# A mixture of experts after cross attention: two of four chunks of tokens sorted by expert, two left dense

## The chip, the cores and the metric

The kernel runs on one core of one Trainium2 chip. The metric is the device time of one execution in microseconds (us). A core has five engines that run beside each other and meet at semaphores: TensorE (PE, with its weight loads as PEld), VectorE (DVE), ScalarE (ACT), GpSimd (POOL) and SyncE (SP), which issues most of the DMAs. Each engine takes its instructions in the order in which the kernel writes them.

## The reference, cut to what matters

2048 tokens of width 128 (32 sequences of 64) go through one cross-attention layer with 8 heads and its own feed-forward part, and then through a mixture of experts. All of it is float32.

```python
x = x + xattn(layernorm(x), ctx, ctx, ...)          # attention, layernorm, relu FFN, layernorm
h = layernorm(x)
logits = h @ router_w.T                              # 16 experts in 4 groups of 4
scores = sigmoid(logits); s = scores + bias
# the 2 best groups by the sum of their 2 best s, then the 4 best experts within them
combine = 2.5 * scores[top4] / sum(scores[top4])     # a (token, expert) matrix, 4 of 16 non-zero
y = silu(h @ gate_w[e]) * (h @ up_w[e]) @ down_w[e]  # for each expert e, 128 x 128 each
routed = sum over e of combine[:, e] * y[e]
shared = silu(h @ sh_gate) * (h @ sh_up) @ sh_down   # two more experts that every token uses
x = x + routed + shared
```

## The kernel before

The 2048 tokens are 16 tiles of 128 (NT), in four chunks of four tiles (CH, TPC; CW = 512 tokens). Attention goes tile by tile (scores, mask, maximum, exponent, turn, attend, project), the feed-forward part and the three layernorms after attention go chunk by chunk. A layernorm is `statistics` on DVE (L1031), `inverse_root` on POOL (L404) and `normalise` on ACT (L677) or DVE; the number in front says which norm: (1, c) the one after attention, (2, c) the one after the relu FFN, (3, c) the one ahead of the experts. The result of (3, c) is turned by PE (`turn_xm`), taken by ACT (`take_xm`), split into a float32r high part and a low part (`mT_high`, `mT_low`), and multiplied with the router's weights (`route`, DVE's `take_logits`). DVE then picks the experts for a batch of two chunks at a time (`bias_scores` to `combine`).

The experts are computed densely. Each of the 18 (two shared, 16 routed) runs over each chunk of 512 tokens: 72 steps, in the order of STEPS. One step is `up` on PE (L1635): six float32r matmuls of 512 columns, three for the gate and three for the up weights (high by high, high by low, low by high); `gate` on ACT (L768, silu); `gate_up` on DVE (L1230, product); for a routed expert `weigh` on POOL (L500), the product with the row of combine weights, which comes by a broadcast DMA from `comb_dram`; and `down` on PE (L1655), either one float32 matmul of 512 columns, which PE runs as two instructions, or, from step 36 on (`split`), three float32r ones, whose parts ACT and DVE make (`act_high`, `act_low`). `down` accumulates a chunk's result in one PSUM bank over all 18 experts. At the end it is turned back (`turn_out`), added to the residual (`add_out`) and stored.

The routed weights come in three loads of six experts into one staging room; `split_hi` on ACT and `split_lo` on POOL make their high and low parts, two experts at a time. SP's third load waits for the sixth `split_lo`, the second for the third.

The order of work on every engine is written out by hand, call by call, at the end of each engine's block. So an engine that comes to a call whose input is late stands still, whatever comes after it in its list. In the excerpt below PE's list begins at L1703, POOL's at L510, ACT's at L797 and DVE's at L1262.

## Time and profile before

| | |
|---|---|
| median of 3 runs | 295.86 us (295.64 to 297.14) |
| span of the profiled execution | 295.2 us; the median of the runs is 0.66 us above it |
| PE busy | 288.6 us, 98% of the span |
| DVE, ACT, POOL busy | 179.9, 160.9, 183.7 us |
| moved by DMA | 29.0 MB |

The page counts an engine as busy while it computes; waits and the issue of DMAs are not busy time. Matmuls are pipelined, so the length of one (0.40 us in the timeline) is longer than the distance to the next one; what PE needs for a group is read from the starts, or from the chain, which puts one behind the other.

### The profile page before, as it was taken

To read this page: it belongs to the slowest core of one execution; us is meant where nothing else is said; L and a number is where in the kernel's file an instruction comes from. 1 tells how busy PE (TensorE), PEld (TensorE's weight loads), DVE (VectorE), ACT (ScalarE), POOL (GpSimd) and SP (SyncE) were. 2 spreads that over 40 slices of the span, in tenths; PEclk is the share of its full clock that TensorE was granted. 3 is DMA by queue.
4 is the path that set the end of the run, shared out by engine and by line. 5 is a ranking of instruction groups with operands and counts; after the bars stand their busy time and mean duration, and the time that the engine had idled before them with its cause. 6 is when DMAs were issued, how large, how long until landed. Compare 5 with 4: busy or idle time off the path is not lost.

```text
span 295.2 us, 4566 instructions
## 1 busy us (share of the span) xinstructions
PE 288.6 (98%) x1458; PEld 211.3 (72%) x1458; DVE 179.9 (61%) x477; ACT 160.9 (54%) x297; POOL 183.7 (62%) x167
## 2 busy tenths in 40 slices
PE   7999999999999999999999999999999999999995
PEld 7564667756877678866766666757668888888884
DVE  0818854646865676777464347387855756566662
ACT  2555677577479566955634352744164555546451
POOL 2125777456747577262777778766606787878781
PEclk9999999999999999999999999999999999999999
DMA  5799800000030000300662323330027236324101
GB/s 188 260 263 249 286 6 1 0 2 0 3 107 0 3 1 2 107 0 10 246 244 80 142 74 120 120 118 2 0 74 278 85 142 211 108 111 143 71 2 71
DMA packets 9575, 29.01 MB, mean 98 GB/s; under 512 B 1232, under 2 KB 2256, under 8 KB 9424
## 3 DMA queue, kind: packets, MB, share of 16 engines
q1 hardware_dynamic: 8688, 27.15, 27.6%
q10 hardware_dynamic: 864, 1.57, 1.6%
q8 instruction: 12, 0.20, 0.3%
q14 instruction: 11, 0.09, 0.1%
HBM read 27.54 MB, written 1.18 MB: 97 GB/s over the span
## 4 chain that ended last, share of the span: by engine, by line
PE 87%; DVE 5%; issue 3%; DMA 2%; ACT 1%; POOL 1%; ACTq 0%; DVEq 0%; POOLq 0%
PE bank L1470 16%; PE bank L1471 15%; PE bank L1472 15%; PE bank L1553 10%; PE bank L1680 9%; PE bank L1541 6%; PE bank L1513 5%; PE bank L1522 3%; PE bank L1582 3%; PE bank L1575 3%; DMA w_in<-in_w_attn 2%; PE bank L1604 1%; PE bank L1595 1%; PE bank L1568 1%; PE bank L1686 1%
## 5 line engine op out<-in xcount | busy, mean ns | idle before, releaser
L507 POOL TENSOR_TENSOR k_T<-x_T,k_T 128x512 f32<-128x512 f32 x64 | 94.7, 1489 | 41.2 <-DVE x_T L1241 31.2
L772 ACT ACTIVATE x_T<-bank 128x512 f32<-128x512 f32 x72 | 42.7, 598 | 69.4 <-PE bank L1472 68.3
L1241 DVE TENSOR_TENSOR x_T<-bank,x_T 128x512 f32<-128x512 f32 x64 | 43.8, 689 | 50.6 <-ACT x_T L772 27.6
L1470 PE MATMUL bank<-mT_hi,we_hi 128*128 128x512 f32 x144 | 62.6, 435 | 0.1
L1471 PE MATMUL bank<-mT_lo,we_hi 128*128 128x512 f32 x144 | 56.9, 395 | 0.0
L1472 PE MATMUL bank<-mT_hi,we_lo 128*128 128x512 f32 x144 | 56.8, 395 | 0.0
L1680 PE MATMUL bank<-k_T,w_in 128*128 128x512 f32 x74 | 34.7, 594 | 0.0
L1470 PEld LDWEIGHTS bank<-mT_hi,we_hi 128*128 128x128 f32 x144 | 27.1, 188 | 9.7 <-issue 3.8
L1553 PEld LDWEIGHTS bank<-vo,o_T 128*128 128x128 f32 x256 | 30.2, 192 | 4.2 <-issue 3.0
L1471 PEld LDWEIGHTS bank<-mT_lo,we_hi 128*128 128x128 f32 x144 | 27.1, 188 | 8.2 <-issue 2.9
L1553 PE MATMUL bank<-vo,o_T 128*128 128x128 f32 x256 | 31.8, 278 | 0.0
L1472 PEld LDWEIGHTS bank<-mT_hi,we_lo 128*128 128x128 f32 x144 | 27.0, 188 | 6.5
L674 ACT COPY k_T<-bank 128x512 f32<-128x512 f32 x32 | 18.6, 590 | 15.6 <-PE bank L1472 14.8
L1246 DVE TENSOR_TENSOR act_lo<-k_T,act_hi 128x512 fp32r<-128x512 f32 x33 | 22.5, 682 | 1.6 <-ACT act_hi L781 1.6
L429 POOL TENSOR_TENSOR sc_m<-sc_m,nmax 128x512 f32<-128x512 f32 x16 | 17.0, 1067 | 9.2 <-DVE nmax L1092 9.2
L703 ACT COPY o_T<-bank 128x512 f32<-128x512 f32 x32 | 17.9, 589 | 8.1 <-PE bank L1541 8.1
L437 POOL TENSOR_TENSOR prob<-sc_m,rsum 128x512 f32<-128x512 f32 x16 | 16.7, 1046 | 8.5 <-DVE rsum L1099 4.4
L413 POOL TENSOR_TENSOR rstd<-var_eps,neg_half 128x4 f32<-128x4 f32 x12 | 12.4, 1031 | 14.9 <-DVE var_eps L1055 14.9
L1680 PEld LDWEIGHTS bank<-k_T,w_in 128*128 128x128 f32 x74 | 13.6, 190 | 10.9 <-issue 10.1
L1085 DVE SCALAR_TENSOR_TENSOR sc_m<-bank,rstd_in,mask_add 128x512 f32<-128x512 f32 x16 | 12.0, 749 | 14.3 <-PE bank L1513 6.3
L781 ACT CAST act_hi<-k_T 128x512 fp32r<-128x512 f32 x33 | 20.3, 614 | 0.3 <-DVE k_T L1241 0.3
L1541 PE MATMUL bank<-prob_T,ctx_all 64*128 64x256 f32 x64 | 18.1, 402 | 0.0
(131 smaller groups left out, 498.4 us busy)
## 6 DMA issues: line engine op xcount, KB each, us to landing
k_T<-comb_dram SPq DMA_DIRECT2D x32, 512.0 KB, 3.7
w_in<-in_w_gu SPq DMA_DIRECT2D x3, 768.0 KB, 4.6
w_in<-in_w_dn SPq DMA_DIRECT2D x1, 1152.0 KB, 19.0
w_in<-in_w_attn ACTq DMA_DIRECT2D x4, 256.0 KB, 5.5
w_in<-in_w_attn SPq DMA_DIRECT2D x2, 512.0 KB, 8.4
ctx_swap<-in_ctx_in SPq DMA_DIRECT2D x2, 384.0 KB, 15.7
out_x<-ctx_all SPq DMA_DIRECT2D x3, 256.0 KB, 4.7
x_all<-in_x SPq DMA_DIRECT2D x2, 256.0 KB, 6.9
```

Source lines behind the costliest of these rows:

```text
L507: pool.tensor_tensor(act[n % 4], s_u[n % 2], comb[u % RING][:, c % 2 * CW:(c % 2 + 1) * CW], ALU.mult).then_inc(weighed_ready, 1)
L674: a.copy(k_T[c % 2][:, :, h, :], key_bank[i][:].rearrange("p (b s) -> p b s", s=SEQ)).then_inc(key_free[i], 1)
L772: a.activation(silu[n % 2], h_bank[n % 2][:], ACT.Silu).then_inc(silu_ready, 1)
L781: a.copy(act_hi[n % LAG][:], act[n % 4]).then_inc(act_hi_ready, 1)
L1241: v.tensor_tensor(into, u_bank[n % 2][:], silu[n % 2], ALU.mult).then_inc(s_u_ready, 1)
L1246: v.tensor_tensor(act_lo[n % LAG][:], act[n % 4], act_hi[n % LAG][:].bitcast(F32), ALU.subtract).then_inc(act_lo_ready, 1)
L1470: pe.matmul(dst, w_hi, m_hi, start=start, stop=False)
L1471: pe.matmul(dst, w_hi, m_lo, start=False, stop=False)
L1472: return pe.matmul(dst, w_lo, m_hi, start=False, stop=stop)
L1541: last = pe.matmul(o_bank[j][:].rearrange("p (h b s) -> p h b s", b=2, s=SEQ)[:, :, s, :], held[rows, n, :], prob_T[n % 2][rows, :, s, :], ...
L1553: last = pe.matmul(av_bank[:, 0:P], o_T[n % 2][:, h % 2, h // 2, :], vo[:, h, :], start=(h == 0), stop=(h == NH - 1))
L1680: pe.matmul(acc[c][:], dn[:, e, :], act[n % 4], start=start, stop=stop).then_inc(down_full, 1)
```

## The change

Chunks 0 and 1 (1024 tokens, 4096 pairs of a token and one of its four experts) no longer go through the 16 routed experts densely. Every pair gets a slot in a table sorted by expert, in which each expert's rows begin at a multiple of 128. BLOCKS = 47 blocks of 128 slots hold every possible case; all 47 are computed, whatever the routing is, and slots that no pair uses hold zeros.

- DVE's `pick`, PE's `ranks` (nine small matmuls with a triangle and with ones) and DVE's `place` find the slots; `name_blocks` writes each block's expert, `weights_of_slots` the weight of each pair.
- POOL's `dispatch` scatters the normalised rows of a tile to their slots in DRAM, 32 indirect DMAs of 128 rows of 512 bytes (8 tiles by 4 choices). The slots are zeroed at the start by one DMA.
- SP loads four blocks at a time (`load_rows`, 12 groups). For each block PE turns the rows (`turn_rows`), reads the block's expert into a register (`read_experts`, one load for each block), does three float32r matmuls of 256 columns, gate and up side by side (`up_rows`), with the weights at an address from the register, turns the product (`turn_act`) and does one float32 matmul of 128 columns (`down_rows`). ACT and DVE move and split what lies between, two blocks at a time (24 pairs). SP stores the results to DRAM (`store_rows`).
- POOL's `gather` brings them back by another 32 indirect DMAs, after the last store, two for each later dense step; DVE's `add_routed` multiplies by the pair's weight and adds.
- The shared experts of chunks 0 and 1 stay dense (4 steps), with `down` by tokens (four float32 matmuls of 128 columns) and `add_shared`. Chunks 2 and 3 stay dense: 36 steps, so 40 in all. Steps 6 to 13 (chunk 2, experts 2 to 9) lie ahead of the blocks (PRE = 14), 26 steps behind them. DVE weighs in steps 6 to 13 and then in every second one, POOL in the others; of the 26, the 13 steps that POOL weighs or that need no weight, short of the last ones, have a split `down`.
- Routing is done for chunks 0 and 1 together, then for chunk 2, then for chunk 3.

The lists of calls after the change, around the dispatch:

- PE: ..., project(12), turn_xm(1), turn_probs(15), project(13), attend(14), route(1), project(14), attend(15), up(0), turn_x1(2), project(15), ffn_up(2,0), up(1), ffn_up(2,1), down(0), ffn_down(2), ranks, down(1), up(2), turn_x1(3), up(3), ffn_up(3,0), down(2), ffn_up(3,1), down(3), ffn_down(3), turn_xm(2), route(2), up(4), turn_xm(3), up(5), route(3), down(4), down(5), turn_combine(0), read_experts(0), up(6) to up(13) with down(6) to down(11) between, turn_rows(0), down(12), down(13), the blocks, the other steps.
- DVE: ..., take_logits(1), bias_scores(0), group_scores(0), add_ctx(14), keep_groups(0), mT_low(1), keep_experts(0), pick, add_ctx(15), gate_up(0), add_ffn(2), statistics(2,2), place, name_blocks, statistics(1,3), gate_up(1), combine(0), weights_of_slots, add_shared(0), gate_up(2), residual(2), statistics(3,2), gate_up(3), add_ffn(3), statistics(2,3), add_shared(1), take_logits(2), mT_low(2), residual(3), statistics(3,3), gate_up(4), routing of chunk 2, gate_up(5), mT_low(3), take_logits(3), take_combine(0), routing of chunk 3, gate_up(6), ...
- POOL: ..., inverse_root(3,1), inverse_root(1,2), add_beta(3), add_b2(2), split_lo(3), split_lo(4), inverse_root(1,3), split_lo(5), inverse_root(2,2), add_b2(3), split_lo(6), 16 scatters, inverse_root(3,2), 6 scatters, inverse_root(2,3), 8 scatters, inverse_root(3,3), 2 scatters, split_lo(7), split_lo(8), dn_low, then weigh and gather.
- ACT: ..., gate(0), turn_x1(2), hidden(2,0), gate(1), hidden(2,1), normalise(1,3), gate(2), split_hi(5), normalise(2,2), gate(3), split_hi(6), turn_x1(3), hidden(3,0), hidden(3,1), normalise(3,2), take_xm(2), mT_high(2), normalise(2,3), gate(4), ..., normalise(3,3), gate(5), take_xm(3), ..., then for the blocks rows_high (each second pair), gate_rows, turned_act, take_rows.

```diff
-RING = 4
+RING = 8
+SC = 2
+ST = SC * TPC
+BLOCKS = (ST * P * TOPK + NE * (P - 1)) // P
+PAIRS = (BLOCKS + 1) // 2
+GROUPS = (PAIRS + 1) // 2
+XS_RING, Y_RING, YK_RING = 4, 3, 8
+PRE = 14
 GU = 2 * P
...
-        STEPS = order(0, 1) + order(2, 3)
+        SHARED = [(e, c) for c in range(3) for e in range(NSH)]
+        STEPS = SHARED + [(e, 2) for e in range(NSH, NX)] + [(e, 3) for e in range(NX)]
...
+        def weigher(n):
+
+            return "dve" if n < PRE or n % 2 else "pool"
...
+            def load_rows(g):
+
+                if g == 0:
+                    sp.wait_ge(dispatched, 16 * ST * TOPK)
+                if g >= XS_RING:
+                    sp.wait_ge(xT_full, g - XS_RING + 1)
+                n = group_blocks(g)
+                sp.dma_start(xs_in[g % XS_RING][:, 0:n * P].rearrange("p (b d) -> p b d", d=P),
+                             xs_rows[:, 4 * g:4 * g + n, :]).then_inc(xs_loaded[g % XS_RING], 16)
...
+            store_combine(0)
+            for u in range(RING):
+                load_weights(u)
+            for g in range(XS_RING):
+                load_rows(g)
+            for u in range(RING, NE):
+                load_weights(u)
+            for g in range(GROUPS):
+                if g + XS_RING < GROUPS:
+                    load_rows(g + XS_RING)
+                if g == 2:
+                    store_combine(1)
+                store_rows(g)
+            for u in range(NE, 2 * NE):
+                load_weights(u)
+                if u == 2 * NE - 4:
+                    store(2)
...
+            def dispatch(a, b):
+
+                for m in range(a, b):
+                    t, k = divmod(m, TOPK)
+                    if m == 0:
+                        pool.wait_ge(slots_ready, 1)
+                        pool.wait_ge(zeros_out, 16)
+                    if m % (TPC * TOPK) == 0:
+                        pool.wait_ge(norm_ready[3], m // (TPC * TOPK) + 1)
+                    pool.indirect_dma_start(xs_dram[:], bass.IndirectOffsetOnAxis(ap=slot_at[:, t, k:k + 1], axis=0),
+                                            xm_keep[:, t, :], None).then_inc(dispatched, 16)
+
+            def gather(m):
+
+                t, k = divmod(m, TOPK)
+                if m == 0:
+                    for i in range(Y_RING):
+                        pool.wait_ge(y_stored[i], 16 * len(range(i, GROUPS, Y_RING)))
+                if m >= YK_RING:
+                    pool.wait_ge(yk_added, m - YK_RING + 1)
+                pool.indirect_dma_start(yk[m % YK_RING], None, y_dram[:],
+                                        bass.IndirectOffsetOnAxis(ap=slot_at[:, t, k:k + 1], axis=0)
+                                        ).then_inc(yk_loaded[m % YK_RING], 16)
...
+            def place():
+
+                v.wait_ge(rank_full, 1)
+                v.wait_ge(rank_consts, 5)
+                before = post_bank[:, 0:ST * NE].rearrange("p (t e) -> p t e", e=NE)
+                count = post_bank[:, ST * NE:(ST + 1) * NE]
+                done(v.tensor_tensor(over, count.unsqueeze(2).to_broadcast([P, NE, ST]),
+                                     edges.unsqueeze(1).to_broadcast([P, NE, ST]), ALU.is_gt))
+                done(v.tensor_reduce(blocks_of, over, AX.X, ALU.add))
+                done(v.tensor_tensor_scan(blocks_to, ones_e, blocks_of, 0.0, ALU.mult, ALU.add))
+                done(v.tensor_tensor(blocks_before, blocks_to, blocks_of, ALU.subtract))
+                v.scalar_tensor_tensor(slot, blocks_before.unsqueeze(1).to_broadcast([P, ST, NE]), float(P), before,
+                                       ALU.mult, ALU.add).then_inc(rank_taken, 1)
+                v.wait_ge(rank_taken, 1)
+                done(v.scalar_tensor_tensor(slot, slot, 1.0, picked[:, 0:ST, :].bitcast(F32), ALU.add, ALU.mult))
+                for t in range(ST):
+                    last = v.max(slot8[:, t, :], slot[:, t, :])
+                done(last)
+                v.tensor_scalar(slot_at[:], slot8[:, :, 0:TOPK], -1.0, None, ALU.add).then_inc(slots_ready, 1)
...
+            def add_routed(m):
+
+                t, k = divmod(m, TOPK)
+                v.wait_ge(yk_loaded[m % YK_RING], 16 * (m // YK_RING + 1))
+                if m:
+                    v.wait_ge(yk_added, m)
+                else:
+                    v.wait_ge(rows_added, SC)
+                ins = v.scalar_tensor_tensor(x2[:, t, :], yk[m % YK_RING], w_top[:, t, k:k + 1], x2[:, t, :],
+                                             ALU.mult, ALU.add).then_inc(yk_added, 1)
...
+            def turn_rows(g):
+
+                pe.wait_ge(xs_loaded[g % XS_RING], 16 * (g // XS_RING + 1))
+                if g == 0:
+                    pe.wait_ge(rows_added, SC)
+                else:
+                    pe.wait_ge(xb_lo_ready, g)
+                for b in range(group_blocks(g)):
+                    now = slice(b * P, (b + 1) * P)
+                    last = pe.transpose(xT_bank[:, now], xs_in[g % XS_RING][:, now], ident[:])
+                last.then_inc(xT_full, 1)
+
+            expert = {}
+
+            def read_experts(g):
+
+                if g == 0:
+                    pe.wait_ge(experts_ready, 1)
+                for b in range(group_blocks(g)):
+                    expert[4 * g + b] = pe.value_load(block_expert[0:1, 4 * g + b:4 * g + b + 1],
+                                                      min_val=NSH, max_val=NX - 1)
...
+            def up_rows(p):
+
+                if p < 2:
+                    pe.wait_ge(silu_ready, PRE)
+                    pe.wait_ge(s_u_ready, PRE)
+                else:
+                    pe.wait_ge(act_b_ready, p - 1)
+                pe.wait_ge(xb_lo_ready, p // 2 + 1)
+                for b in range(pair_blocks(p)):
+                    chosen = bass.ds(expert[2 * p + b], 1)
+                    now = slice((p % 2 * 2 + b) * P, (p % 2 * 2 + b + 1) * P)
+                    to = hu_bank[p % 2][:, b * GU:(b + 1) * GU]
+                    hi, lo = (x[p // 2 % 2][:, now] for x in (xb_hi, xb_lo))
+                    pe.matmul(to, hi, we_hi[:, chosen, :], start=True, stop=False)
+                    pe.matmul(to, hi, we_lo[:, chosen, :], start=False, stop=False)
+                    last = pe.matmul(to, lo, we_hi[:, chosen, :], start=False, stop=True)
+                last.then_inc(hu_full, 1)
...
+            def down_rows(p):
+
+                pe.wait_ge(aT_ready, p + 1)
+                if p == 0:
+                    pe.wait_ge(comb_T_ready, 1)
+                if p:
+                    pe.wait_ge(y_taken, p)
+                for b in range(pair_blocks(p)):
+                    last = pe.matmul(y_bank[:, b * P:(b + 1) * P], aT[p % 4][:, b * P:(b + 1) * P],
+                                     dn[:, bass.ds(expert[2 * p + b], 1), :], start=True, stop=True)
+                last.then_inc(y_full, 1)
...
```

## Rows read from the trace of the kernel before

**Rows 1.** Page, part 1: busy microseconds, share of the span, instructions, by engine.
```profile
PE 288.6 (98%) x1458; PEld 211.3 (72%) x1458; DVE 179.9 (61%) x477; ACT 160.9 (54%) x297; POOL 183.7 (62%) x167
```

**Rows 2.** Page, part 2: TensorE's granted clock in 40 slices, tenths of full speed.
```profile
PEclk9999999999999999999999999999999999999999
```

**Rows 3.** Chain that ended last, in order of time: start, length, what, count.
```profile
113.68 0.44 PE bank L1522 x4
...
119.22 0.80 PE bank L1604 x8
...
121.90 1.06 PE bank L1541 x8
...
126.38 1.78 PE bank L1553 x16
...
133.84 1.97 PE bank L1582 x16
```

**Rows 4.** Timeline of PE: start, length, line, operation; two neighbours of one group.
```profile
184.84 0.40 PE L1471 MATMUL bank<-mT_lo,we_hi 128*128 128x512 f32 x1
185.07 0.40 PE L1472 MATMUL bank<-mT_hi,we_lo 128*128 128x512 f32 x1
```

**Rows 5.** The same chain from 159 us on.
```profile
159.71 3.43 PE bank L1680 x8
...
289.81 0.89 PE bank L1696 x8
290.71 0.45 PE bank L1686 x4
```

**Rows 6.** Timeline of DVE: first batch's routing, and one set of statistics.
```profile
122.14 0.21 DVE L1161 TENSOR_SCALAR k_T<-k_T 128x128 f32<-128x128 f32 x1
...
126.57 0.29 DVE L1195 TENSOR_TENSOR k_T<-k_T 128x128 f32<-128x128 f32 x1
...
129.08 0.86 DVE L1045 BATCH_NORM_STATS2 stat<-ctx_all 128x6 f32<-128x128 f32 x4
...
130.47 0.16 DVE L1055 TENSOR_SCALAR var_eps<-mean_var 128x4 f32<-128x4 f32 x1
130.54 0.70 DVE L1204 MAX8 top<-k_T 128x8 f32<-128x16 f32 x8
...
132.55 0.16 DVE L1208 MATCH_REPLACE8 k_T<-top,k_T 128x20 f32<-128x20 f32 x1
```

**Rows 7.** Timeline of ACT: the second normalisation of chunk 1.
```profile
114.64 1.65 ACT L690 ACTIVATE cen<-ctx_all,shift,rstd 128x128 f32<-128x128 f32 x4
```

**Rows 8.** Timeline of POOL: one inverse root with its two small operations.
```profile
130.71 1.04 POOL L413 TENSOR_TENSOR rstd<-var_eps,neg_half 128x4 f32<-128x4 f32 x1 [1.02 <-DVE var_eps L1055]
...
132.23 0.20 POOL L424 TENSOR_TENSOR shift<-neg_mean,rstd_g 128x4 f32<-128x4 f32 x1
```

**Rows 9.** Groups by line and form: xcount | busy, mean ns | idle before.
```profile
L507 POOL TENSOR_TENSOR k_T<-x_T,k_T 128x512 f32<-128x512 f32 x64 | 94.7, 1489 | 41.2 <-DVE x_T L1241 31.2 <-PE bank L1680 8.6 <-DMA k_T<-comb_dram 1.1
L1241 DVE TENSOR_TENSOR x_T<-bank,x_T 128x512 f32<-128x512 f32 x64 | 43.8, 689 | 50.6 <-ACT x_T L772 27.6 <-PE bank L1472 11.9 <-POOL k_T L507 10.9
L772 ACT ACTIVATE x_T<-bank 128x512 f32<-128x512 f32 x72 | 42.7, 598 | 69.4 <-PE bank L1472 68.3 <-DVE x_T L1241 0.9
L487 POOL TENSOR_TENSOR we_lo<-w_in,we_hi 128x512 fp32r<-128x512 f32 x9 | 11.5, 1282 | 7.2 <-ACT we_hi L766 7.2
L1113 DVE TENSOR_TENSOR mT_lo<-xm_T,mT_hi 128x512 fp32r<-128x512 f32 x4 | 4.5, 1115 | 2.6 <-ACT mT_hi L739 2.6
L1141 DVE SCALAR_TENSOR_TENSOR qk_c<-qk_sum,bank 128x256 f32<-128x256 f32 x4 | 1.7, 414 | 0.0
L745 ACT CAST key_room<-qk_c 128x256 fp32r<-128x256 f32 x4 | 1.6, 406 | 2.0 <-DVE qk_c L1141 2.0
```

**Rows 10.** Timeline of SP's queue: issuing a DMA of 128 rows of 512 bytes.
```profile
136.77 0.33 SPq L387 DMA_DIRECT2D comb_dram<-comb_T  x1
```

**Rows 11.** Page, part 6: DMA issues, size of one, median us to landing.
```profile
w_in<-in_w_gu SPq DMA_DIRECT2D x3, 768.0 KB, 4.6
...
out_x<-ctx_all SPq DMA_DIRECT2D x3, 256.0 KB, 4.7
```

More of the change, by code:

```diff
@@ L928, in _ @@
             heads_out(12, 0)
-            gate(0)
+            split_hi(3)
             heads_out(13, 0)
@@ L932, in _ @@
             spread(14)
+            normalise(3, 1)
             spread(15)
-            normalise(3, 1)
+            take_xm(1)
             heads_out(14, 0)
-            take_xm(1)
+            heads_out(14, 1)
+            router_sigmoid(0)
             mT_high(1)
-            heads_out(14, 1)
-            gate(1)
-            router_sigmoid(0)
+            split_hi(4)
             normalise(1, 2)
@@ L1659, in down @@
                     pe.wait_ge(ld_dn, 16)
[L1660 removed]
                     pe.wait_ge(o_taken[1], NT)
[L1662 to L1663 removed]
+                if c < SC:
+                    if c and e == 0:
+                        pe.wait_ge(rows_added, c)
+                    pe.wait_ge(s_u_ready, n + 1)
+                    for t in range(TPC):
+                        now = slice(t * P, (t + 1) * P)
+                        last = pe.matmul(rows_bank[:, now], act[n % 4][:, now], dn[:, e, :],
+                                         start=e == 0 and t == 0, stop=e == NSH - 1 and t == TPC - 1)
+                    last.then_inc(down_full, 1)
+                    return
                 if n == first_of(2):
[L1665 removed]
+                    pe.wait_ge(o_taken[0], NT)
                 if n == first_of(3):
[L1667 removed]
+                    pe.wait_ge(aT_ready, PAIRS)
                 start, stop = n == first_of(c), n == last_main(c)
@@ L1838, in _ @@
             attend(15)
+            up(0)
+            turn_x1(2)
+            project(15)
+            ffn_up(2, 0)
+            up(1)
+            ffn_up(2, 1)
+            down(0)
+            ffn_down(2)
+            ranks()
+            down(1)
             up(2)
-            turn_x1(2)
+            turn_x1(3)
             up(3)
-            project(15)
-            down(0)
-            down(1)
-            ffn_up(2, 0)
-            up(4)
-            ffn_up(2, 1)
-            down(2)
-            ffn_down(2)
@@ new lines, in _ @@
+            down(2)
+            ffn_up(3, 1)
+            down(3)
+            ffn_down(3)
+            turn_xm(2)
+            route(2)
+            up(4)
+            turn_xm(3)
+            up(5)
+            route(3)
+            down(4)
+            down(5)
+            turn_combine(0)
+            read_experts(0)
+            for n in range(6, PRE):
+                up(n)
+                if n >= 8:
+                    down(n - 2)
+            turn_rows(0)
+            down(PRE - 2)
+            down(PRE - 1)
@@ new lines, in _ @@
+            for q in range(PAIRS):
+                if q % 2 == 0 and q // 2 + 1 < GROUPS:
+                    turn_rows(q // 2 + 1)
+                    read_experts(q // 2 + 1)
+                up_rows(q)
+                if q >= 2:
+                    turn_act(q - 2)
+                if q >= 3:
+                    down_rows(q - 3)
+                if q == 1:
+                    turn_combine(1)
+            up(PRE)
+            turn_act(PAIRS - 2)
+            down_rows(PAIRS - 3)
+            up(PRE + 1)
@@ L1941, in _ @@
+            turn_act(PAIRS - 1)
+            down_rows(PAIRS - 2)
+            down_rows(PAIRS - 1)
+            for n in range(PRE + 2, N):
+                if n == last_main(2) + LAG + 4:
+                    turn_out(2)
+                up(n)
+                if n - LAG >= PRE:
+                    down(n - LAG)
             for n in range(N - LAG, N - 2):
                 down(n)
+            down_tokens(N - 2)
             turn_out(3)
-            down_tokens(N - 2)
-            turn_out(2)
```

733 lines of the change are left out of this document (364 added, 369 removed).

## The prediction

> **What bounds the kernel now.** I read the busy times first: PE is busy for 98% of the span, the other engines for 54 to 62% [rows 1], so PE is the bound and the others have room. The clock's line comes next: full speed in every slice [rows 2]. Third, the chain of waits, which from 112 us on is one PE piece behind the other [rows 3, 5]: what PE is spared is worth its full length, and what makes PE stand still costs its full length, for there is hardly any slack now. Last, the timelines of DVE, ACT and POOL around 110 to 135 us [rows 6 to 8], since there the change puts its new work, and the groups by form for prices [rows 9].
>
> **What PE is spared.** Two neighbouring float32r matmuls of 512 columns start 0.23 us apart [rows 4], so an `up` is 6 x 0.23 = 1.38. A float32 `down` is two instructions of 3.43/8 = 0.43 [rows 5], 0.86; a split one 3 x 0.23 = 0.69. A float32 instruction of 128 columns is 0.89/8 = 0.11, a turn of 128 columns 0.45/4 = 0.11 [rows 5].
> Before: 72 ups, 37 float32 downs, 33 split ones: 99.4 + 31.8 + 22.8 = 154.0. After: 40 ups, 21 float32 downs, 13 split ones and 4 by tokens (8 x 0.11 = 0.89 each): 55.2 + 18.1 + 9.0 + 3.6 = 85.9. The two steps by tokens at the end stay. Spared: 68.1.
> A block costs three float32r matmuls of 256 columns. The trace has none; the bounds are 0.11 (the 128-column row) and 0.23 (the 512-column rows), and I take the half of 0.23, 0.115, as these columns take time in proportion. With two turns and a `down` of two instructions: 0.345 + 0.22 + 0.22 = 0.785, times 47 = 36.9. `ranks` adds nine small matmuls, 1.0. PE's own work falls by 30.2: with no new wait the span would be 265.0 and the time, 0.66 above it as the median of the runs is above this profile's span, 265.7.
>
> **What stands on the path instead.** I walk through the four written lists, on the time axis of the trace; each semaphore I count as 0.1.
> (a) `turn_xm(1)` now comes right behind `project(12)`. That ended at 113.68 [rows 3], without up(0) at 112.3; the normalisation that it needs ends at 114.64 + 1.65 = 116.3 [rows 7], and its DVE chain is not earlier. PE waits 4 us that were filled before, then turns, projects, attends and routes (0.44 + 0.44 + 1.78 + 1.06 + 0.80 [rows 3]) until 120.9.
> (b) Logits and exponent 0.7 (an estimate for two short operations), then routing: 122.14 to 126.86 is 4.7, the choice of experts 130.54 to 132.71 is 2.2 [rows 6]; between them `add_ctx` 0.3 and `mT_low` 1.1 [rows 9]; then pick, add_ctx, `gate_up(0)` 1.3. That is 131.2. PE: `down(0)` 0.89, `ffn_down(2)` 1.97 [rows 3]; DVE: `add_ffn` 0.69, statistics 1.55 (129.08 to 130.63) [rows 6]: 136.4. `ranks` is hidden behind the statistics. `place` is eight maxima, 0.70, and eight short operations of 0.2 to 0.3 [rows 6]: 2.7. The slots are there at 139.1.
> (c) POOL can't scatter yet: ahead of the scatters in its list stand inverse_root(1,3), split_lo(5), inverse_root(2,2), add_b2(3) and split_lo(6). `name_blocks` (two operations of 768 elements, at 689 ns for 512, and one short one) 2.2; statistics(1,3) 1.55; inverse root 1.72 (130.71 to 132.43) [rows 8]; normalise 1.65; gate(2) and split_hi(5) 1.2 [rows 9]; split_lo(5) 1.28; the third load of weights, which waits for that, 0.33 + 4.6 [rows 10, 11]; split_hi(6) 0.6; split_lo(6) 1.28; with semaphores 156.3. In these 17 us PE has down(1) to up(3), 4.1 us, and stands still for the rest. `ffn_up(3,0)` waits for ACT, which is behind split_hi(6); with its followers, 5.5 us, PE is at 160.5.
> (d) Each scatter costs POOL d. The trace has no DMA from POOL. The lower bound is 0.33, SP's issue of the same 128 rows of 512 bytes [rows 10]; the upper is 1.49, POOL's costliest ordinary operation [rows 9]; a short POOL operation, the inverse root alone, takes 1.04 [rows 8]. I take d = 0.7, the middle of 0.33 and 1.04, as descriptors made by a program should cost more than SP's. What queues behind: inverse_root(3,2) stands behind 16 scatters, (2,3) behind 22, (3,3) behind 30, and PE's `turn_xm(3)` stands ahead of up(6). Root (3,3) ends at 156.3 + 30d + 1.24 + 1.72 + 1.24 = 160.5 + 30d (below d = 0.33 the chain over DVE keeps it at 170). Normalise 1.65, turn 0.44, up(5) 1.38, route 0.80, two downs 1.72, a turn: up(6) at 166.6 + 30d, 187.6.
> (e) Steps 6 to 13: 8 x (1.38 + 0.86) = 17.9. Their first weight waits on DVE for the routing of chunk 3 (about 6), gate_up and weighing (0.69 + 1.1), while PE has 4.1 of ups: 3.7 more. The blocks begin at 188.2 + 30d. By then the rows have long landed (two scatters, a landing and a load, each under 4.7 [rows 11]): the scatters' cost is not their landing, but the roots queued between them.
> (f) The 24 pairs of blocks: PE 1.57 each; ACT 3 x 0.41 + 0.60/2 = 1.53, DVE 0.41 + 0.34 [rows 9]: just under PE. Five casts ahead of the first pair, filling and draining: 3. Blocks 40 in all. Loads and stores of 256 KB, 4.7 [rows 11], have three pairs' time, which also just fits; without that cover each group of 12 would lose some 0.5, 6.
> (g) Behind: 26 x 1.38 + 11 x 0.86 + 13 x 0.69 = 54.2, the tokens' steps and turns 2.7: 57.0. POOL there has 12 products of 1.49 and 32 gathers of d, 40 of 57 us: hidden. DVE has per step 0.69, a weighing or an `act_low` (0.89 on average) and two additions of 0.29, together 2.16 against PE's 2.15: hidden, with nothing to spare; 5 us if it isn't. From PE's last row (291.16) to the end 4.0.
> Sum: 188.2 + 30d + 40 + 57.0 + 4.0 + 0.66 = 289.9 + 30d, with d = 0.7 **310.9**, so 311; 300 at d = 0.33, 321 at 1.04.
>
> **A page on the register loads.** PE reads 47 experts from SBUF into registers, which no row shows; by the nearest, PE's shortest instruction 0.11 and SP's issue 0.33, they cost 5 to 16 us if PE's matmuls wait for them, and nothing if its sequencer runs ahead. I take nothing, since PE has queued matmuls meanwhile. The Trainium skill ("DMA: Bandwidth & Descriptors", Latency and other measured facts) gives a `tensor_load` a floor of about 600 ns; by it alone the sum would be 28 higher, 339. No row here shows it.
>
> **A page on the clock.** The clock was at its upper level, 2.4 GHz, all the time, with PE never idle [rows 1, 2]. Here PE would stand still for stretches of 7 us and more. If the clock fell to 1.2 GHz there, only the 6 us of work between root (3,3) and up(6) are on the path: 6 more, 317; the work before that ends in a wait anyway. The Trainium skill ("TensorE: Matmul & The Clock Gate", Part 1) says that an idle PE is put to half clock until it has been busy again; no run yet shows it.
>
> **Rivals.**
> 1. Faster: the scatters hide. The time is 133.6 + (start of the scatters) + 30d, so it falls below 294.4 if start + 30d is under 160.8. If my walk (c) is ten us too long, because the splits and the load are done by then (start 146), and d is 0.33: 289.5; if the walk is also too long in (a), (b) and (e): 280. For it: ACT, DVE and POOL are idle for 38% and more [rows 1], and 30 us of PE's work go. Against: the lists put that idle time elsewhere.
> 2. The block phase is bound by PE's sequencer: 47 x 0.33 = 16 more, 327. For: four loads stand in a row ahead of each second pair, and every block forms three addresses. Against: only that PE may run ahead.
> 3. The 256-column matmuls gain nothing by being short: 47 x 3 x 0.115 = 16 more, 327. Against: the 128-column rows at 0.11.
> 4. Slow scatters, d = 1.49: 335.
> 5. The change doesn't save what it says: all 47 blocks are computed, where the 4096 pairs would fill 32; that is in the sum already (15 x 0.785 = 12 us).
>
> **Chances.** As forecast, 300 to 321: 0.42. Rivals 2 to 4 or sums of them, above 321: 0.23. Rival 1, below 294.4: 0.27. Between 294.4 and 297.3: 0.08. A measurement of this kernel can't tell less than about 0.5%, 1.5 us, from no change. Faster 0.27, same 0.08, slower 0.65. The range 284 to 342 leaves out about 0.10 at each end: 284 is rival 1 with half of the rest of the walk gone, 342 rivals 2 or 3 with d = 1.04 and the smaller losses of (f) and (g). The forecast's own range is 300 to 321.
>
> **What would show it.** PE idle for some 30 to 40 us between 112 and 190 us, most of it ahead of the turns of chunks 2 and 3; scatters on POOL beginning near 156, 17 us behind the slots; up(6) near 188, the blocks from about 209 to 249, then PE full again. It is wrong if POOL begins its scatters near 140, if (3,3) doesn't wait for them, or if the pairs take much more than 1.6 us.

## The result, and the profile after

The changed kernel takes 391.35 us (median of 3 runs, 389.48 to 393.92), the kernel before 295.86: 1.323 times as long, 95% interval 1.312 to 1.334. The forecast was 311, with a range that ended at 342. That it would be slower was right; by how much was wrong by 80 us. The medians below leave out an execution in the chip's slower state, of which two of the kernels had one each (with it the sixth would be at 348.1).

The page of the changed kernel: busy times, PE's row and the clock's row of the 40 slices (9.8 us each), and the chain of waits by engine.

```profile
PE 290.1 (74%) x1536; PEld 217.7 (56%) x1536; DVE 201.8 (51%) x556; ACT 164.1 (42%) x328; POOL 171.6 (44%) x186
...
PE   7999999989979756520507398766667876977796
...
PEclk9999999999998975885557979698898996999999
...
PE 47%; POOL 14%; DVE 14%; issue 12%; DMA 7%; ACT 4%; DVEq 0%; ACTq 0%; POOLq 0%
```

No engine is the bound any more: PE falls from 98% of the span [rows 1] to 74%. PE's row is thin from slice 14 on (5 to 7), has a hole in slices 18 to 21 (166 to 206 us), and a plain of 6 to 8 behind it that fills only in places. The clock, full in every slice before [rows 2], is below full in half of them from slice 13 on. The chain that was PE from 112 us on [rows 3, 5] now runs over POOL, DVE, DMA and "issue". So there are three places to look at: the hole, the blocks, and the dense steps behind them. The thin slices ahead of the hole come back with the ninth experiment.

**The hole.** POOL's timeline (start, duration, line, operation; in brackets the idle time before and what ended it). L638 is a scatter, L523 opens an inverse root:

```profile
162.89 1.25 POOL L638 DMA_INDIRECT xs_dram<-xm_keep,slot_at  x1 [0.18 <-issue]
164.45 0.96 POOL L638 DMA_INDIRECT xs_dram<-xm_keep,slot_at  x1 [0.30 <-issue]
165.72 0.96 POOL L638 DMA_INDIRECT xs_dram<-xm_keep,slot_at  x1 [0.31 <-issue]
...
183.09 1.06 POOL L523 TENSOR_TENSOR rstd<-var_eps,neg_half 128x4 f32<-128x4 f32 x1
...
191.97 1.04 POOL L523 TENSOR_TENSOR rstd<-var_eps,neg_half 128x4 f32<-128x4 f32 x1
...
203.80 1.05 POOL L523 TENSOR_TENSOR rstd<-var_eps,neg_half 128x4 f32<-128x4 f32 x1
```

A scatter comes every 1.26 us: 0.96 busy and 0.30 of issue. The roots of chunks 2 and 3 wait in POOL's queue for 16, 22 and 30 of them, though the first one's input (var_eps on DVE) was there at 162.8. PE's timeline shows who waits for the roots:

```profile
186.26 1.09 PE L1792 MATMUL bank<-ident,cen 128*128 128x128 f32 x4 [17.16 <-ACT cen L809]
...
206.95 1.09 PE L1792 MATMUL bank<-ident,cen 128*128 128x128 f32 x4 [13.18 <-ACT cen L809]
...
215.05 0.47 PE L1667 MATMUL bank<-mT_hi,we_hi 128*128 128x512 f32 x1 [1.58 <-issue]
...
225.49 0.79 PE L1667 MATMUL bank<-mT_hi,we_hi 128*128 128x512 f32 x1 [6.70 <-DVE x_T L1368]
```

The first two are turn_xm(2) and turn_xm(3), each behind the normalisation (ACT L809) that needs a root. up(6) starts at 215.05. The last row is up(8): DVE's gate_up(6), for which PE waits here, stands behind chunk 3's routing.

**The blocks.** PE's timeline over one group of four blocks. L1912 turns the rows of the next group; L1938 and L1939 are the first two of a block's three matmuls:

```profile
272.69 0.60 PE L1912 MATMUL bank<-ident,act_lo 128*128 128x128 f32 x4
275.36 0.38 PE L1938 MATMUL bank<-we_hi,mT_hi 128*128 x1 [2.07 <-DVE mT_lo L1451]
275.58 0.28 PE L1939 MATMUL bank<-we_lo,mT_hi 128*128 x1
...
276.76 0.37 PE L1938 MATMUL bank<-we_hi,mT_hi 128*128 x1
...
278.21 0.60 PE L1912 MATMUL bank<-ident,act_lo 128*128 128x128 f32 x4
281.06 0.38 PE L1938 MATMUL bank<-we_hi,mT_hi 128*128 x1 [2.25 <-DVE mT_lo L1451]
```

One pair follows the other within 1.4 us (275.36 to 276.76), as forecast; but ahead of every second pair PE stands still, mostly for 2.1 to 2.3 us. The bracket names DVE's mT_lo, the operation that met the last semaphore. What lies between the turn and the stalled matmul in PE's own program is the four reads of an expert number into a register, which the profile doesn't count as busy.

**Behind the blocks.** The groups by line (busy, mean ns, idle before and its releasers): a gather on POOL, its addition on DVE.

```profile
L649 POOL DMA_INDIRECT o_T<-y_dram,slot_at x32 | 32.2, 1006 | 8.9 <-issue 6.4 <-DVE ctx_all L1473 2.2 <-PE bank L1901 0.3
L1473 DVE SCALAR_TENSOR_TENSOR ctx_all<-o_T,qk_both,ctx_all 128x128 f32<-128x128 f32 x32 | 19.0, 595 | 11.8 <-DMA o_T<-y_dram,slot_at 10.8
```

DVE stands 10.8 us for landings, ahead of additions that have a gate_up behind them, and an addition takes 0.59 us in the mean and not 0.29. By itself one takes 0.34 to 0.35; those that start together with one of POOL's `weigh` (330.82 and 337.01 on DVE, 330.76 and 336.97 on POOL) take 1.4.

### The profile page after: what moved, and what is told of

It reads as the page before. It is cut to its first block, busy times and chain, and to the rows that moved or that the text cites. A ratio compares the mean times of both kernels' runs of the same rounds, so it can differ in the third digit from the quotient of the medians.

```text
span 392.2 us, 5197 instructions
## 1 busy us (share of the span) xinstructions
PE 290.1 (74%) x1536; PEld 217.7 (56%) x1536; DVE 201.8 (51%) x556; ACT 164.1 (42%) x328; POOL 171.6 (44%) x186
## 4 chain that ended last, share of the span: by engine, by line
PE 47%; POOL 14%; DVE 14%; issue 12%; DMA 7%; ACT 4%; DVEq 0%; ACTq 0%; POOLq 0%
POOL xs_dram L638 7%; DMA o_T<-y_dram,slot_at 6%; PE bank L1750 6%; PE bank L1667 4%; PE bank L1710 4%; PE bank L1669 4%; PE bank L1668 4%; PE bank L1738 4%; PE bank L1962 3%; PE bank L1901 3%; PE bank L1938 3%; POOL o_T L649 2%; PE bank L1779 2%; PE bank L1940 2%; PE bank L1939 2%
## 5 line engine op out<-in xcount | busy, mean ns | idle before, releaser
L1667 PE MATMUL bank<-mT_hi,we_hi 128*128 128x512 f32 x80 | 43.3, 541 | 20.3 <-DVE x_T L1368 16.1
L612 POOL TENSOR_TENSOR k_T<-x_T,k_T 128x512 f32<-128x512 f32 x12 | 16.9, 1411 | 80.1 <-DVE x_T L1368 80.0
L891 ACT ACTIVATE x_T<-bank 128x512 f32<-128x512 f32 x40 | 23.8, 597 | 44.2 <-PE bank L1669 36.5
L649 POOL DMA_INDIRECT o_T<-y_dram,slot_at x32 | 32.2, 1006 | 8.9 <-issue 6.4
L638 POOL DMA_INDIRECT xs_dram<-xm_keep,slot_at x32 | 31.2, 975 | 9.2 <-issue 9.2
L1668 PE MATMUL bank<-mT_lo,we_hi 128*128 128x512 f32 x80 | 34.2, 428 | 0.0
L1669 PE MATMUL bank<-mT_hi,we_lo 128*128 128x512 f32 x80 | 34.0, 425 | 0.0
L1938 PE MATMUL bank<-we_hi,mT_hi 128*128 x47 | 17.5, 373 | 20.8 <-DVE mT_lo L1451 18.6
L1460 DVE TENSOR_TENSOR o_T<-bank,ctx_m 128x256 f32<-128x256 f32 (+1 forms) x24 | 10.1, 419 | 38.7 <-ACT ctx_m L918 28.1
L1368 DVE TENSOR_TENSOR x_T<-bank,x_T 128x512 f32<-128x512 f32 x32 | 21.8, 685 | 13.5 <-ACT x_T L891 7.9
L1473 DVE SCALAR_TENSOR_TENSOR ctx_all<-o_T,qk_both,ctx_all 128x128 f32<-128x128 f32 x32 | 19.0, 595 | 11.8 <-DMA o_T<-y_dram,slot_at 10.8
L523 POOL TENSOR_TENSOR rstd<-var_eps,neg_half 128x4 f32<-128x4 f32 x12 | 12.4, 1034 | 27.3 <-DVE var_eps L1183 27.2
L1938 PEld LDWEIGHTS bank<-we_hi,mT_hi 128*128 128x128 f32 x47 | 10.7, 228 | 23.5 <-issue 23.5
```

Source lines behind the costliest of these rows:

```text
L638: pool.indirect_dma_start(xs_dram[:], bass.IndirectOffsetOnAxis(ap=slot_at[:, t, k:k + 1], axis=0), xm_keep[:, t, :], None).then_inc(dispa ...
L649: pool.indirect_dma_start(yk[m % YK_RING], None, y_dram[:], bass.IndirectOffsetOnAxis(ap=slot_at[:, t, k:k + 1], axis=0)).then_inc(yk_load ...
L891: a.activation(silu[n % 2], h_bank[n % 2][:], ACT.Silu).then_inc(silu_ready, 1)
L1368: v.tensor_tensor(into, u_bank[n % 2][:], silu[n % 2], ALU.mult).then_inc(s_u_ready, 1)
L1473: ins = v.scalar_tensor_tensor(x2[:, t, :], yk[m % YK_RING], w_top[:, t, k:k + 1], x2[:, t, :], ALU.mult, ALU.add).then_inc(yk_added, 1)
L1667: pe.matmul(dst, w_hi, m_hi, start=start, stop=False)
```

## The experiments

"Stretch of the blocks" below is the time from the first block's matmul to up(14), the first dense step behind: 64.0 us in the changed kernel (246.7 to 310.7).

**1. Roots ahead of the scatters.**

```diff
-            dispatch(0, 16)
             inverse_root(3, 2)
-            dispatch(16, 22)
+            dispatch(0, 6)
             inverse_root(2, 3)
-            dispatch(22, 30)
+            dispatch(6, 10)
             inverse_root(3, 3)
-            dispatch(30, 32)
+            dispatch(10, 32)
```

> The 32 scatters stay, POOL's three roots stand ahead of them instead of between them: root (3,2) before the first scatter, root (2,3) after 6, root (3,3) after 10 (before: after 16, 22 and 30). Theory A (the roots, queued on POOL behind scatters that are 1.26 us apart, hold chunks 2 and 3): root (3,2) leaves POOL at about 164 us and not 184.4, root (3,3) at about 180 and not 205; up(6) starts near 190 and not at 215; the last scatter still leaves POOL near 207, now beside the dense steps 6 to 13, and the first block begins near 215 and not at 241: 391.4 - 26 = 366 us. Rival B (the start is held by something else, the routing of chunk 3 on DVE or the weights from DRAM): the blocks begin less than 6 us earlier and the time stays over 385.

Measured: 367.7 us, 23.7 less (1.245 times the kernel before, 1.240 to 1.250). In its timelines, roots (3,2), (2,3), (3,3) on POOL:

```profile
162.90 1.04 POOL L523 TENSOR_TENSOR rstd<-var_eps,neg_half 128x4 f32<-128x4 f32 x1 [0.18 <-DVE var_eps L1182]
...
172.47 1.04 POOL L523 TENSOR_TENSOR rstd<-var_eps,neg_half 128x4 f32<-128x4 f32 x1
...
179.26 1.11 POOL L523 TENSOR_TENSOR rstd<-var_eps,neg_half 128x4 f32<-128x4 f32 x1
```

The roots come 20 to 25 us earlier, up(6) at 190.9, the first block's turn at 216.7 (240.8 before). Theory A holds: the scatters cost by what was queued behind them. The wait of 6.8 us for gate_up(6) stays.

**2 and 3. Fixed experts; reads kept but not used.**

```diff
-                    expert[4 * g + b] = pe.value_load(block_expert[0:1, 4 * g + b:4 * g + b + 1],
-                                                      min_val=NSH, max_val=NX - 1)
+                    expert[4 * g + b] = NSH + (4 * g + b) * NE // BLOCKS
```

The third has this line, and the read stays ahead of it with its value unused.

> Leaves the registers out: each block takes a fixed expert (2 + b*16/47), so PE reads no expert number and no weight has a register address; the tokens' own choice of weights is thereby left out, the work is the same in instructions and sizes. Theory A (four reads of an expert number ahead of each second pair hold PE for about 2.2 us, 12 times): the stretch from the first block's turn to the first dense step behind it falls from 73 us to 45 or 47, the time to 391.4 - 26 = 365 us. Rival C (the stretch is set by the round trip through ACT and DVE, or by the clock): the reads only fill a wait that is there anyway, the stretch stays over 67 us and the time over 385.

> As the kernel with fixed experts, but PE still reads the 47 expert numbers into registers, in the same places, and makes no use of them: parts the reads from the register addresses. If the reads are the cost (theory A): within 4 us of the changed kernel, 387 to 391 us. If the addresses that are computed ahead of each matmul are the cost (rival D): as fast as the kernel without reads, about 365 us.

Measured: 363.3 and 385.0 us (1.232 and 1.302 times, each within 0.006). The stretch of the blocks is 37.3 us without reads, 58.7 with reads and fixed addresses, 64.0 with both. PE's waits in it, first of the second kernel, then of the third (reader, releaser: us in all, times, longest):

```profile
PE bank L1912 <- DMA act_lo<-xs_dram: 1.2, 2, 0.9
```

```profile
PE bank L1938 <- DVE mT_lo L1451: 13.9, 7, 2.1
```

Without reads PE waits for almost nothing, and its clock is full (PE busy, PEld, DVE, ACT, POOL; then the clock):

```profile
240.00:260.00 20.00, 19.60 (x168) 19.01 (x168) 9.27 (x21) 14.95 (x39) 3.29 (x4) 1.00 0.47 134
260.00:280.00 20.00, 19.11 (x159) 18.41 (x159) 7.63 (x17) 14.29 (x41) 0.00 (x0) 1.00 0.41 116
```

So the releaser that the profile names, DVE's mT_lo, was not the cause: the same DVE work is there and PE doesn't wait for it. The reads cost 21.7 us (385.0 - 363.3), 0.46 for each of 47; register addresses cost 6.4 more, and the third kernel missed its expectation by 2 us because of them. The round trip through ACT and DVE (rival C) doesn't bound the blocks.

Not all of the reads' cost is standing still. In its stretch of the blocks the second kernel has PE busy for 36.2 of 37.3 us at a granted clock of 1.00, the third for 44.2 of 58.7 at 0.88. So of the 21.4 us between them some 13 are PE standing still, and 8 are matmuls that take longer at the lower clock.

**4. No gathers.** POOL's loop over `gather` and the additions' wait for the landing are taken out.

> Leaves out the 32 gathers of the blocks' results; DVE's 32 additions stay and take what lies in the buffers, with no wait for a landing. Theory A (the additions wait for gathers that land 3.5 to 4.5 us after their issue and hold DVE's gate_up of the dense steps behind them): the stretch behind the blocks falls from 71 us to the 58 forecast, the time to about 378 us. Rival E (the dense steps behind the blocks are held by the clock or by ACT): the stretch stays over 67 us and the time over 386.

Measured: 378.4 us, 12.9 less. PE's waits behind the blocks on DVE's gate_up, in the changed kernel and without gathers:

```profile
PE bank L1667 <- DVE x_T L1368: 9.4, 6, 3.9
```

```profile
PE bank L1662 <- DVE x_T L1364: 1.5, 5, 0.5
```

**5. These three together.** The edits of 1, 2 and 4 in one kernel.

> The first, second and fourth experiment in one kernel: POOL's roots ahead of the scatters, fixed experts without reads, no gathers (so the choice of weights and the sums of the blocks' results are left out). Theory A (three costs, in three stretches that don't overlap): their gains add, 391.4 - 23.7 - 28.1 - 12.9 = 326.7 us, and what is left over 311 is the late start (the slots 7 us late, the routing of chunk 3 ahead of gate_up(6) another 6.8) and the clock. Rival F (a stretch made shorter only uncovers the next wait, DVE's routing or the landing of rows and weights): part of the gain is lost, over 335 us.

Measured: 323.8 us (1.094 times, 1.090 to 1.099). The three gains, 23.7 + 28.1 + 12.9 = 64.7, add, and 2.8 more: three separate costs.

**6. Reads packed and hoisted.** DVE packs four expert numbers into one integer by multiplications and additions, and PE takes them apart (a branch that never runs is left out of the last line):

```diff
+                    for i in range(GROUPS):
+                        codes[i] = pe.value_load(block_expert[0:1, i:i + 1])
...
+                code = codes[g]
                 for b in range(group_blocks(g)):
-                    expert[4 * g + b] = pe.value_load(block_expert[0:1, 4 * g + b:4 * g + b + 1],
-                                                      min_val=NSH, max_val=NX - 1)
+                    expert[4 * g + b] = pe.snap(((code >> (4 * b)) & (NE - 1)) + NSH)
```

> All of the computation. POOL's roots ahead of the scatters as in the first experiment; four expert numbers packed into one integer on DVE, the 12 integers read into registers ahead of up(6) and unpacked by register arithmetic, so that no read stands between the blocks; the routing of chunk 3 moved behind gate_up(13) on DVE and ACT. Theory A: of the 28 us that fixed experts gained, the reads are 21 (the stretch of the blocks' matmuls was 62.6 us with reads and addresses, 57.4 with reads alone, 36.0 with neither) and come back, the addresses' 5 stay; the blocks begin 2.7 us earlier, as the rows land at 213.9 and not earlier: 367.7 - 21.4 - 2.7 = 343.6 us. Rival G (the register arithmetic, two or three instructions ahead of each block's matmuls, costs what the reads cost): over 358 us.

Measured: 347.2 us (346.1 to 349.1), 3.6 over what was expected. The stretch of the blocks is 41.2 us, so 23 of it are gone and the arithmetic on registers is cheap (rival G falls). What failed is the smaller part: the routing that was moved behind gate_up(13) now stands ahead of rows_low(0), and the wait came back at the blocks' door:

```profile
PE bank L1916 <- DVE mT_lo L1455: 6.1, 1, 6.1
PE bank L1916 <- DMA act_lo<-xs_dram: 4.2, 4, 2.4
```

**7. Gathers spread.**

```diff
-                while gathered < 2 * (n - PRE + 1) and gathered < ST * TOPK:
+                while gathered < 4 * (n - PRE + 1) // 3 and gathered < ST * TOPK:
...
-                while added < 2 * (n - PRE) - 2 and added < ST * TOPK:
+                while added < 4 * (n - PRE + 1) // 3 - 5 and added < ST * TOPK:
```

> The changed kernel with the 32 gathers spread 4 to every 3 dense steps (before: 2 to each step), and each addition at least 5 gathers behind the newest; all of the computation. Theory A (DVE waits for gathers that POOL, at 1.26 us for each beside its 1.29 us weightings, can't issue at 2 to a step): of the 12.9 us that leaving the gathers out gained, 8 to 10 come back: 382 us. Rival H (POOL's gathers and weightings, 57 us in all, are the bound of the stretch wherever they stand): under 3 us, over 388.

Measured: 381.8 us, 9.6 of the 12.9 back. Nothing of the gathers' work is gone; they were too dense, and each addition too close behind its gather. DVE's additions now wait for landings for 0.9 us in all and not 10.8. Which of the two, the density or the distance, is worth more is not parted.

**8. Scatters of 64 rows.** `slot_at` and `xm_keep` are cut to partitions 0 to 63.

> Each of the 32 scatters sends 64 rows instead of 128 (the other half of the tokens' rows are left out). If the 1.26 us of a scatter on POOL are a cost of the instruction: 1.2 to 1.26 us again, the roots and the time as before within 3 us. If they are a cost of each row: 0.3 of issue + 0.48 = 0.78 us, the last scatter leaves POOL 15 us earlier and the time falls to 376 us.

Measured in one profiled run: 389.6 us, and on POOL's timeline

```profile
164.41 0.90 POOL L638 DMA_INDIRECT xs_dram<-xm_keep,slot_at  x1 [0.30 <-issue]
165.61 0.90 POOL L638 DMA_INDIRECT xs_dram<-xm_keep,slot_at  x1 [0.30 <-issue]
```

Half the rows take 1.20 instead of 1.26 us: nearly all of it is the instruction's own cost.

**9. All mended.** On top of 6 and 7: the first five scatters in POOL's idle time from 144 us on; chunk 3's routing in pieces between pairs 1 to 5 on DVE, the casts of the down weights between the blocks on ACT:

```diff
                 gate_up_rows(p)
+                if p == 1:
+                    bias_scores(2)
+                    group_scores(2)
                 if p == 2:
+                    keep_groups(2)
+                if p == 3:
+                    keep_experts(2)
+                if p == 4:
+                    combine(2)
+                if p == 8:
                     take_combine(1)
```

> All of the computation. On top of the packed reads and the roots ahead of the scatters: the first 5 scatters sent from 146 us on, in POOL's idle time; chunk 3's routing taken apart and put between the pairs 1 to 5 of the blocks on DVE, so that neither gate_up(6) nor the first rows_low waits for it; the splitting of the down weights moved between the blocks on ACT; the gathers spread 4 to 3 steps. Theory A: 348.1 - 9.6 (the gathers, as measured) - 6.1 (the wait for rows_low behind the routing) = 332 us; still above the kernel before, since with no gathers at all 324 were left: the dense work of chunks 0 and 1 that used to run beside the serial chain of chunks 2 and 3 is not there any more. Rival I (a wait that is taken away uncovers the next, as with the routing in the sixth experiment): over 338 us.

Measured: 323.6 us, 68 below the changed kernel and 8 below what was expected. It is still 1.098 times the kernel before (1.093 to 1.104). Where the rest lies (PE busy is the first number behind the length, the clock the third from the end):

```profile
130.00:150.00 20.00, 9.28 (x48) 7.90 (x47) 14.48 (x81) 2.23 (x4) 4.46 (x6) 0.73 0.02 7
150.00:170.00 20.00, 13.50 (x66) 10.22 (x64) 9.27 (x29) 9.91 (x21) 16.21 (x18) 0.84 0.20 66
170.00:190.00 20.00, 10.99 (x35) 7.48 (x35) 10.02 (x51) 8.29 (x15) 15.66 (x18) 0.66 0.15 48
190.00:210.00 20.00, 20.00 (x72) 13.46 (x71) 13.36 (x17) 9.20 (x14) 10.52 (x11) 0.91 0.75 225
```

From 190 to 210 us PE is full. From 130 to 190 it is busy for 33.8 of 60 us and idle for 26, at a clock of 0.66 to 0.84. In the kernel before PE is busy for 98% of the whole span, and its chain runs through these 60 us piece behind piece [rows 1, 3, 5].

**10 and 11. PE kept warm.** Transposes into an unused bank ahead of turn_xm(2) and turn_xm(3), 70 and 60 in the tenth, 138 and 105 in the eleventh:

```diff
+            warm(138)
             turn_xm(2)
             route(2)
             up(4)
+            warm(105)
             turn_xm(3)
```

> The changed kernel with 70 and 60 transposes into an unused bank ahead of PE's two long waits (17.2 and 13.2 us) for the roots behind the scatters, so that PE is not idle in them. Theory J (the half clock after an idle stretch costs what the records show it costs there): turn_xm(3), up(5), route(3), down(4) and (5), 8 us from 207 to 215 at 1.2 GHz, take about 4 to 5 at 2.4 GHz, up(6) and the end come 3 us earlier: 388 us; the granted clock between 180 and 210 rises from 0.50 to over 0.8. Rival K (the clock in that stretch costs nothing, as the chain runs through DVE and ACT): within 1 us of the changed kernel.

> As the tenth experiment, whose transposes ended 9.6 and 5.5 us ahead of the wait's end and left the clock at 0.50 there: now 138 and 105 of them, by their 0.113 us each some 15.6 and 11.9 us, to the end of both waits (17.2 and 13.2 us). Theory J (half clock costs what the records show): turn_xm(3) to down(5), 8 us from 207 at 1.2 GHz, take 4 to 5, up(6) and the end come 3 us earlier than in the changed kernel: 388 us. Rival K (it costs nothing here): within 1 us of the changed kernel's 391.4. If the transposes overrun the waits, later instead.

Measured: 390.1 and 388.8 us. The tenth tells nothing of the clock: its transposes, 0.113 us each, ended 5.5 us ahead of turn_xm(3), which then ran at 1.2 GHz as before. In the eleventh the clock is full there:

```profile
205.14 0.63 PE L1798 MATMUL bank<-ident,cen 128*128 128x128 f32 x4 [1.58 <-ACT cen L809]
205.52 0.48 PE L1667 MATMUL bank<-mT_hi,we_hi 128*128 128x512 f32 x1
205.84 0.40 PE L1668 MATMUL bank<-mT_lo,we_hi 128*128 128x512 f32 x1
...
212.19 0.47 PE L1667 MATMUL bank<-mT_hi,we_hi 128*128 128x512 f32 x1 [1.57 <-issue]
```

From turn_xm(3) to up(6) it takes 7.05 us, against 8.10 in the changed kernel: 1 us, not 3, as 1.6 us at the end are "issue" and no PE work, and 0.5 a wait for ACT. Where the "issue" stands, ahead of up(6), PE's list has the four reads of `read_experts(0)`; in the kernel with fixed experts, without reads, up(6) starts 0.03 us behind the turn ahead of it (212.45 and 212.48). The time fell by 2.5 us, with a ratio (1.310 to 1.318) that overlaps that of the changed kernel; the clock in this stretch is worth 1 us by the rows, and what the other 1.5 are stays open. The profiled runs can't tell: root (2,2) starts on POOL 1.9 us earlier in the eleventh (154.37, against 156.23), before its first transpose at 168.1.

**12. No scatters.** The ninth kernel without its six calls of `dispatch`.

> The ninth experiment with its 32 scatters left out (the blocks then work on rows of zeros, and the sums of the tokens' experts are left out); the rows are loaded once the slots are known. Theory L (what is left over the kernel before, 28 us, is PE's idle time between 130 and 190 us in the serial chain of chunks 2 and 3, which no scatter holds any more): within 3 us of the ninth experiment, 321 to 325 us. Rival M (the scatters still hold the start): 8 or more us faster, under 316.

Measured: 324.2 us, within 0.6 of the ninth kernel. Once they are in the right place, 32 scatters, 40 us of POOL, cost nothing that shows. What keeps the repaired kernel above the one before lies in the time from 130 to 190 us. PE's longest waits there, in the ninth kernel:

```profile
PE bank L1893 <- DVE k_T L1369: 9.8, 2, 7.6
PE bank L1784 <- ACT x_T L844: 5.0, 1, 5.0
PE bank L1804 <- ACT cen L811: 4.8, 1, 4.8
PE bank L1679 <- issue: 4.3, 2, 3.3
```

The second and the third are the serial chain of chunks 2 and 3, ffn_up(3,0) and turn_xm(3). The 7.6 us of the first are down(1), which waits for gate_up(1); on DVE that stands behind add_ffn(2), `place`, `name_blocks` and two sets of statistics. The 3.3 us of "issue" stand ahead of up(6), where the twelve reads are. So a part of what is left is the sort's own work, in its place in the lists, and was not mended. That the dense steps of chunks 0 and 1 filled these waits before is argued from the rows of before and not shown: a version that keeps some of them there, one chunk dense and fewer sorted, was not built.

## Why the prediction was wrong, by its own steps

Term by term, on the profiled run of the changed kernel, with the median of the runs as its end:

- **(a): late by 3.5.** turn_xm(1) starts at 117.8, forecast for 116.3; route(1) ends at 124.4, forecast for 120.9. What lies between took 6.6 us and not 4.5, at a granted clock of 0.77 from 117 to 124.4 us, behind a wait of 2.6.
- **(b): mis-sized by 3.7.** From route(1) to the slots it took 21.9 us, not 18.2; with (a) they are there at 146.3, not at 139.1. Two readings hold more than the 3.7. ffn_down(2), 138.05 to 141.3, took 3.27 us and not the 1.97 of [rows 3], at a granted clock of 0.66. And three of the routing's operations on DVE took 1.24 to 1.39 us each, where the kernel before has 0.28 to 0.29, while POOL worked beside them, which it did not before. That POOL's work is what slows them no run tests. The first of the three, with POOL's row, after; then the first of the three before:

```profile
127.68 1.29 POOL L567 TENSOR_TENSOR x_b<-cen,b_beta 128x512 f32<-128x512 f32 x1 [7.37 <-issue]
127.73 1.39 DVE L1309 TENSOR_TENSOR k_T<-k_T 128x128 f32<-128x128 f32 x1
```

```profile
124.66 0.29 DVE L1183 TENSOR_TENSOR k_T<-k_T 128x128 f32<-128x128 f32 x1
```

- **(c): right in its own length,** 16.6 us from the slots to the first scatter, forecast 17.2. With (a) and (b) the scatters start at 162.9 and not at 156.3: 6.6.
- **(d): the mechanism there, the size wrong.** A scatter is 1.26, inside the bounds 0.33 to 1.49 but not the 0.7 taken: 30 x 0.56 = 16.8 us. The reason given, the middle between SP's issue and a short POOL operation, had nothing for the 0.30 of issue between two. The nearest row by engine, POOL's 1.04 for a short operation [rows 8], would have served better than the middle with another engine's queue. From root (3,3) to up(6) it took 9.9 us and not 6.1: 3.8 more, of which the eleventh experiment gives 1 to the clock, and 1.6 are the "issue" ahead of up(6), where the first four reads stand.
- **(e): mis-sized by 4.2.** From up(6) to the first block 25.8, not 21.6; the wait behind chunk 3's routing is 6.7, not 3.7.
- **(f): failed where it took nothing.** From the first turn (240.8) to up(16) (317.1) it took 76.3 us. The forecast was 40 for the blocks, and 2.8 for up(14) and up(15), which lie in this piece: 42.8. The pair itself is right: 1.4 to 1.6 us at 2.4 GHz, and the kernel with fixed experts needs 46.9 for the same piece. The sentence that failed is "I take nothing, since PE has queued matmuls meanwhile": in the blocks PE has too little queued ahead of the reads, stands still, and has a lower clock behind. Reads and addresses are 29.4 of the 33.5 us too few (28.1 by the medians of the runs), the filling and draining of the pipeline, 46.9 against 42.8, the others. Rival 2 had the mechanism, with 0.33 for each block; measured were 28.1 / 47 = 0.60.
- **(g): failed where it called the gathers hidden.** 74.3 from there to the end, 58.9 forecast (61.7 less the two ups). Within the profiled spans it is 75.2, and 62.0 without gathers. The forecast had POOL's and DVE's sums beside PE's, all of which fit; what it left out is the order, an addition that waits for a landing with PE's next gate_up behind it. The gathers cost 12.9 by the fourth experiment, so the allowance "5 us if it isn't" was too small by 8. What the other 2.5 are, no run parts.

Together 6.6 + 16.8 + 3.8 + 4.2 + 33.5 + 15.4 = 80.3, which is 391.35 less 311. The range ended at 342 since its upper end joined only two or three of these mishaps, while nearly all fell on one side. The three largest were a "taken at nothing", a "middle" and a "hidden".

The mechanism on which the forecast of slower rested, PE idle because the roots are queued between scatters, is shown by the first experiment. The forecast had idle time without scatters too, 4 us in (a) and some 13 in (c); the twelfth experiment shows 26 us between 130 and 190 that stay when no scatter is sent.

**The price of a read, and of the clock.** PE's reads of an expert number into registers cost 21.7 us, 0.46 each, in the comparison of the second and third experiment, the lower clock included. The Trainium skill ("DMA: Bandwidth & Descriptors", Latency and other measured facts) has a floor of about 600 ns for a `tensor_load`; by that rule the 47 would cost 28 us, an estimate. The order of size agrees, the trace's 0.46 is lower, and the measurement decides.

The granted clock was 0.50 from 180 to 210 us, after PE had stood still in the wait of 17.2 us, and neighbouring 512-column matmuls were 0.43 us apart there against 0.23 at full clock [rows 4]. The Trainium skill ("TensorE: Matmul & The Clock Gate", Part 1) says that an idle PE falls to half clock; the trace agrees. The forecast's 6 us for the piece between root (3,3) and up(6) were 1 in the eleventh experiment. But the step "the work before that ends in a wait anyway" failed in (a) and (b), and the forecast had no lower clock in the blocks, where it takes 8 of the 21.4 us between the second and third experiment.

## What to carry to other kernels

Walk each engine's queue and not its sum of busy time: what stands behind a slow instruction in program order (a root behind scatters, a gate_up behind an addition that waits for a landing, matmuls behind a register read) costs the path even where that engine is half idle. Read values that choose addresses ahead of the loop, packed several to a word, and keep them in registers. And before work is spared on the engine that bounds the kernel, ask what it covered: here 28 us of loss remain when the scatters, the gathers and most of the reads are mended, in a stretch where dense steps had stood before.

## What the runs showed of the hardware

An indirect DMA from POOL took 0.96 us and 0.30 us of issue with 128 rows and 0.90 + 0.30 with 64; a gather 1.01 busy, with a median of 2.9 us from its issue to its landing. A read of a number from SBUF into a register of PE cost 0.46 us of the kernel's time, the lower clock behind it included, and the profile shows the gap as "issue" or as a wait for whatever semaphore had come last; with twelve reads ahead of the loop and shifts and masks inside, the blocks took 41.2 us, 3.9 over those with no registers at all. Matmuls of 256 columns started 0.12 us apart at 2.4 GHz, those of 512 columns 0.23, so the shorter ones lost nothing. DVE operations of 128 x 128 that take 0.28 to 0.35 us elsewhere took 1.2 to 1.4 beside POOL's operations of 128 x 512; the cause is not tested.
